# Two window starts in one VectorE register, taken apart by mask and shift

**Profile.** The page is one execution under the profiler, slowest core; times in us unless marked ns, Lnnn a source line. Parts: engine busy times, 40 slices in busy tenths (PEclk is TensorE's granted clock), DMA queues, the critical chain, the costliest instruction groups (busy, mean ns, idle before and its releaser), DMA issues. The chain is left out here.

```text
span 1392.0 us, 33657 instructions
## 1 busy us (share of the span) xinstructions
PE 1054.2 (76%) x9008; PEld 738.0 (53%) x9008; DVE 1122.5 (81%) x5345; ACT 833.3 (60%) x2576; POOL 951.2 (68%) x1173
## 2 busy tenths in 40 slices
PE   1227576665778989999758998898988998898854
PEld 0101000010157889887547776676776777677642
DVE  8979798897956767565458989888898979898767
ACT  5367577575722101022348979888798879888633
POOL 4667777575777777574068888888888888888510
PEclk9855555565557999999557869878798869888655
DMA  8000000000010000012465545555555555555801
GB/s 305 0 19 22 17 22 17 19 18 18 17 28 18 23 19 22 16 51 82 135 184 141 145 130 149 138 137 143 136 146 138 141 134 146 137 146 138 67 1 23
DMA packets 102739, 117.93 MB, mean 85 GB/s; under 512 B 28289, under 2 KB 86556, under 8 KB 102428
## 3 DMA queue, kind: packets, MB, share of 16 engines
q0 software_dynamic: 35584, 56.95, 17.3%
q1 hardware_dynamic: 65180, 50.51, 13.3%
q10 hardware_dynamic: 1792, 8.36, 1.5%
HBM read 91.69 MB, written 24.04 MB: 83 GB/s over the span
## 5 line engine op out<-in xcount | busy, mean ns | idle before, releaser
L1027 POOL DMA_INDIRECT row_ring<-target_rows,rec_ring x464 | 452.1, 974 | 106.1 <-issue 75.8
L439 POOL DMA_INDIRECT edge_records<-record_ring,row_i x416 | 404.5, 972 | 130.1 <-issue 130.1
L354 PE MATMUL ps_counts<-dst_hot,src_hot 128*128 128x500 bf16 x416 | 199.7, 583 | 142.6 <-issue 89.7
L354 PEld LDWEIGHTS ps_counts<-dst_hot,src_hot 128*128 128x128 bf16 x416 | 28.5, 104 | 313.3 <-ACT src_hot L493 170.4
L1095 ACT ACTIVATE turn<-ps_turn 128x512 bf16<-128x512 bf16 x232 | 138.0, 595 | 82.5 <-PE ps_turn L1042 79.9
L1076 PE MATMUL ps_sum<-row_ring,edge_weight 128*128 128x65 f32 x928 | 185.2, 333 | 1.7 <-DVE sum_slots L1177 1.4
L1103 ACT ACTIVATE by_src<-neg,score 128x128 f32<-128x128 bf16 x464 | 159.8, 393 | 42.1 <-DVE hidden_relu L1168 39.5
L1051 PE MATMUL ps_hid<-parts_of_pair,turn 128*128 128x145 bf16 x1392 | 176.9, 261 | 2.2 <-DVE hidden_sum L1151 1.9
L746 DVE TENSOR_SCALAR dst_hot<-iota_cols,column_in_window 128x500 bf16<-128x500 f16 x416 | 145.7, 391 | 34.5 <-issue 34.5
L1151 DVE TENSOR_TENSOR hidden_sum<-ps_hid,row_ring 128x290 f32<-128x290 f32 x232 | 105.1, 453 | 81.4 <-PE ps_hid L1053 44.1
L1089 ACT ACTIVATE edge_weight<-by_src,shift 128x128 f32<-128x128 f32 x464 | 157.7, 387 | 4.0 <-DVE shift L1184 4.0
(11 more groups left out here) (251 smaller groups left out, 2273.7 us busy)
## 6 DMA issues: line engine op xcount, KB each, us to landing
parts_of_pair<-source_rows SPq DMA_DIRECT2D x232, 108.8 KB
edge_records<-pad_records ACTq DMA_DIRECT2D x8, 986.0 KB, 12.5
rec_ring<-edge_records SPq DMA_DIRECT2D x58, 136.0 KB
row_ring<-target_rows,rec_ring POOLq DMA_INDIRECT x464
edge_records<-record_ring,row_i POOLq DMA_INDIRECT x416
attr_ring<-in_attr SPq DMA_DIRECT2D x26, 112.0 KB
source_rows<-adjacency SPq DMA_DIRECT2D x25, 108.8 KB
target_rows<-adjacency SPq DMA_DIRECT2D x25, 104.5 KB
```

What stands on the lines that cost most here:

```text
L354: last = nc.tensor.matmul(ps_c[s][:], src_hot[:, s, j, :], dst_hot[:, s, j, :], start=(j == 0), stop=(j == 1))
L439: pool.indirect_dma_start(table[:, :], bass.IndirectOffsetOnAxis(ap=row_i[:, t:t + 1], axis=0), ring[:, j % SLOTS, k, :], None).then_inc(s ...
L1027: pool.indirect_dma_start(rows[:, t, :], None, qtable[:, :], bass.IndirectOffsetOnAxis(ap=rec[:, t, 0:1].bitcast(I32), axis=0)).then_inc(g ...
```

**Starting point.**

- measured time, median of 3: 1396.11 us (1395.22 to 1397.42)
- profiled execution: its time, its span: 1393.79 us, 1392.0 us
- VectorE busy over the span: 1122.5 us (81%)
- VectorE busy in 100 to 395 us (counting the pairs): 267.71 of 295.00 us
- TensorE busy in 100 to 395 us: 192.45 us, granted clock 0.53
- VectorE busy in 420 to 646 us (the convolutions): 147.30 of 226.00 us
- last scatter of GpSimd issued: 645.17 us
- a store of the node tables still issued: 689.91 us
- first gather of the attention stage: 703.83 us

**Reference program.**

```python
edge_index = jnp.stack([src, dst])
h = jnp.maximum(_layernorm(x, axis=-1), 0.0)
x = x + _L0_gnn_ref(h, edge_index, ...)   # three gcn_conv, each sums h[src] over the edges into dst
h = jnp.maximum(_layernorm(x, axis=-1), 0.0)
x = x + _L1_gnn_ref(h, edge_index, edge_attr_16, ...)   # softmax attention over the edges of a source
```

**Modification.** The window starts are packed when they are made: the start of the odd pair times 4096 plus that of the even pair, 104 words in place of 208. The 52 registers are loaded with 52 such words, at pairs 0 and 104. At each addition the register that the pair shares with its neighbour is masked with 4095 (even pairs) or shifted right by 12 (odd pairs), and the result is the column. No bounds check is emitted for it.

```diff
+WBITS = 12
...
-    win_i = count_mem("window_at", [1, NP], I32)
+    win_i = count_mem("windows_at", [1, NP // 2], I32)
...
-            ch.link(nc.vector.tensor_copy(win_i[:], w_all[0:1, :]))
+            two = w_all[0:1, :].rearrange("p (k s) -> p k s", s=2)
+            ch.link(nc.vector.scalar_tensor_tensor(win_i[:].unsqueeze(2), two[:, :, 1:2], float(1 << WBITS), two[:, :, 0:1], ALU.mult, ALU.add))
...
-            load = Loads(v, "window", N - 1, LOADED)
+            load = Loads(v, "window", ((N - 1) << WBITS) + N - 1, LOADED)
+
+            def window_of(n):
+                two = at[n // 2 % LOADED]
+                one = two >> WBITS if n % 2 else two & ((1 << WBITS) - 1)
+                return nc.s_assert_within(one, 0, N - 1, skip_runtime_bounds_check_because="both halves are window starts, which are nodes")
             for i in range(NP + 2):
-                if i >= 2 and (i - 2) % LOADED == 0:
-                    at = load(win_i, i - 2)
+                if i >= 2 and (i - 2) % (2 * LOADED) == 0:
+                    at = load(win_i, (i - 2) // 2)
...
-                    win = columns[:, :, bass.ds(at[(i - 2) % LOADED], W)]
+                    win = columns[:, :, bass.ds(window_of(i - 2), W)]
```

More of the change, by code:

```diff
@@ L52 @@
 LOADED = 52
+WBITS = 12
+assert N < 1 << WBITS and NP % (2 * LOADED) == 0
 BYTES = {F32: 4, I32: 4, BF16: 2, F16: 2}
```

**Estimate beforehand.** VectorE was taken to bound the loop over the 208 pairs; two of four register loads removed, about 17.2 us, less up to 0.5 us back for each, made about 16 us, hence 1380 us, from 1376 to 1388.

**After the run.** Faster: a run takes 1.2% less time than it did.

The kernel after takes 1378.99 us (median of 4, 1378.11 to 1379.82) against 1396.26 us before (median of 4). The ratio is 0.9876, with a 95% interval of 0.9859 to 0.9893: 17.3 us saved, 14.9 to 19.7 by the interval. The two profiled executions differ by 15.7 us of span (1392.0 to 1376.3).

A forecast was written before the change was run, and what follows sets the result against it.

The forecast's parts named there:

- Two of four holes: Pair loop: removing two of four register loads, about 8.6 us each, saves about 17.2 us of VectorE standing still.
- Part of it comes back: Pair loop: pairs after a hole run faster while GpSimd idles, returning up to 0.5 us per hole, leaving about 16 us.
- The mask and shift hide: Each addition: one more operation like the 46 ns address arithmetic runs on the sequencer while the one-hots occupy VectorE.
- the strongest case for slower: Each addition: taking a register apart stalls the sequencer, 150 ns exposed 208 times, 31 us, about 1411 us; slower: chance 0.04.
- The price of a filling: Pair loop: four loads share 34.5 us of idle time ahead of the one-hots, so one costs about 8.6 us.

**Why the prediction was right, and where its sizes were off.**

**The main cause.** While the registers that hold the window starts are filled from SBUF, VectorE stands still, and VectorE bounds this loop. The change halves the filling: the holes go from 33.9 to 16.8 us in sum, the loop from 312.3 to 297.5 us, the time from 1396.26 to 1378.99 us. Leaving two of the four fillings out with nothing packed or taken apart (half of the counts then land in wrong columns, but the amount of work is the same) gave the same gain: 1377.94 us, a ratio of 0.9883 to the kernel before where the change has 0.9876, and a loop of 297.1 us. So, within the intervals, did a third way: the kernel before with all four fillings, but each cut into loads of 24 and 28 words, took 1378.51 us (ratio 0.9897), with 16.0 us of holes and a loop of 296.7 us. The time follows the sum of the holes, whatever shortens them.

**Two of four holes, about 17.2 us, on the path that sets the end: right.** The idle time ahead of the one-hots fell from 34.5 to 17.3 us, and the attention stage began 13.8 us earlier.

**Part of it comes back: right in kind, too small in size.** The prediction allowed up to 0.5 us back per hole, by pairs that run faster while GpSimd is idle, and so came to about 16 us in all. The loop gained 14.75 us for 17.1 us of holes less, so 2.4 us came back. The cause is as it said: with GpSimd's scatters left out of both kernels (one run of each, read from the loop alone), the two fillings were worth 17.4 us of the loop (287.0 to 269.6), all of their holes. The term was too small because it was read at one hole, the third, which the change leaves in place; the change removes the second and the fourth (at pairs 52 and 156). In the kernel before, GpSimd's batches began as follows on either side of the second hole (162 to 170.5 us), and then of the fourth (319 to 327.6 us):

```profile
158.63 0.18 POOL L436 TENSOR_TENSOR gate<-gate 1x1 f32<-1x1 f32 x1
...
179.18 0.18 POOL L436 TENSOR_TENSOR gate<-gate 1x1 f32<-1x1 f32 x1
...
315.98 0.18 POOL L436 TENSOR_TENSOR gate<-gate 1x1 f32<-1x1 f32 x1 [0.70 <-DVE record_ring L722]
...
344.96 0.18 POOL L436 TENSOR_TENSOR gate<-gate 1x1 f32<-1x1 f32 x1 [8.33 <-DVE record_ring L722]
```

Across the fourth hole, of 8.46 us, the batches began 28.98 us apart instead of the usual 21.47, so it delayed the loop by 7.5 us and gave about 1.0 us back: the row was there to read. Across the second, of 8.36 us, GpSimd still had work in hand and waited for no batch. With that hole gone, VectorE came to its next filling 7.0 us sooner and not 8.36. The first loads of this filling, before and then after, show it, and so this hole had given about 1.4 us back:

```profile
L126 DVEq TENSOR_LOAD <-window_at x1: 2083/2083/2083, 238.8 to 238.8; - x1
```

```profile
L128 DVEq TENSOR_LOAD <-windows_at x1: 2074/2074/2074, 231.8 to 231.8; - x1
```

Also outside the prediction was how much GpSimd holds VectorE up everywhere: without scatters the loop of the kernel after takes 28 us less. In 152 of its 208 pairs the second one-hot starts only as a scatter ends, 9 to 13 ns behind it, and such a pair takes the 1.26 us of a scatter's period and not its own 1.10.

The Trainium skill, in "SBUF — State Buffer", section "Who interferes with whom", says that GpSimd and a VectorE instruction in a 2-port mode share a pair of SBUF ports as an exclusive lock: who comes first holds it for the whole instruction. The trace agrees in part. One-hots and scatters do hold each other up: no one-hot took over 351 ns once the scatters were gone, for up to 585 ns with them. But nothing was held for the whole of a scatter as the profile records it: the pair of one-hots from 192.41 to 193.01 us ran at full speed inside a scatter that lasted from 192.25 to 193.33 us, and it was the scatter that took longer, 1.08 us where most take 0.96. No run here shows whether the one-hots run in a 2-port mode.

**The total, 1380 us for a measured 1378.99.** That it came out within about 1 us is in part luck. The loop gave 1.25 us less than the 16 us said, and the rest of the measured 17.3 us lies outside it: about 0.9 us of span in the two profiles, and what is left is within the interval of 14.9 to 19.7 us. No run here explains a gain outside the loop, and the kernel before, measured twice more beside other runs, took 1394.17 and 1393.6 us, some 2 us less than beside the change.

**The mask and shift hide: right, but the reason was too generous.** They cost at most about 0.4 us of the loop (297.5 with them, 297.1 us without). The prediction let them run beside the whole of the one-hots. In fact an addition's register work starts only when the addition before it has ended, and takes about 70 ns an operation. With nine more register operations (and a move) ahead of each addition, some 0.7 us of register work, the kernel took 1468.51 us: 0.44 us more of the loop an addition, so about 0.3 us was hidden. So the strongest case for slower, a stall at each addition, was real as a mechanism, though nothing shows the 150 ns at which the prediction priced it; the change, which adds 0.05 to 0.08 us an addition, stayed within those 0.3 us.

**The price of a filling: right as read, but not what it seemed.** The prediction took 8.6 us as what loading 52 registers costs. Of that, 2.1 us is the load of the first 26 words and 5.85 us that of the last 26. The last ones begin 104 bytes behind the start of the first. They are slow neither as the later registers nor as the second load in a row: with the cut moved to 96 bytes, no load took more than 1.85 us and a hole fell to about 4 us, and a load of the last 26 alone was as slow as ever (5.87 us). So where a load begins decides, as far as these two cuts tell. It isn't the whole: 28 words took 1.85 us there, where the first 26 words take 2.1 us; why stays open.

**What to carry to other kernels.**

A register load from SBUF stops its engine, and the page shows it only as "issue" ahead of the next instruction; look for the load in the sequencer's rows and read its length per word before choosing how to shorten it. Here two changes of a different kind, halving the words and moving a cut by two words, were worth about the same, 1.2 and 1.0%. Register arithmetic for a dynamic address is free only up to the time between the semaphore that it waits for and the engine's becoming free: read that room off the timeline before filling it.

**What the runs showed of the hardware that was not expected.**

- A register load of 26 words took 2.1 us from the start of a filling and 5.85 us from 104 bytes into it. Loads of 24 and 28 words that all began at a multiple of 16 bytes, counted from the start of the row, took 1.60 to 1.85 us. The slow ones all began 8 bytes past such a multiple; no other offset was tried, and the counts changed together with the offsets.
- Register operations of 40 ns on VectorE's sequencer start some 70 ns apart where each needs the result of the one before; others weren't tried.
- A loop bound by VectorE can run at GpSimd's period: 1.26 us a pair with scatters, 1.10 us without.
